# A two-layer decoder kernel: queries before values, constants in three loads, the latent drain reordered, the shared expert in one product, the mask built in attention turns

## The diff under test

The load of the constants becomes three: the identity first, the cosines and head masks after the first two batches, the causal mask's values after the first weights; the lower-triangle part is no longer loaded. For the first batch the query product is put ahead of the value product (`f2` after `f3`). The causal mask's copy for the latent attention is made after the first turn. In the turn that drains the latent attention, TensorE computes the weighted sum ahead of the router's logits and of the second part of block 0's product, and a part of block 1's product moves to the end of that turn; VectorE and ScalarE follow that order. After each mixture some batches are normalised by ScalarE (two of eight after the first, four of eight after the second) and VectorE keeps the rest. The three steps of the token mask move from the end of the first mixture into three attention turns. In the second mixture the shared expert's gate and up columns stand side by side in one product, whose lower 64 rows give the gate and upper 64 rows the up part; its later steps work on 64 rows, and products and residual additions around it are put in another order. The weights of block 0 are laid out on the host to match.

```diff
     RULE0 = Phase("rule0", dict(lg_e=1, r1=1, r2=1, r3=8, r4=1, r5=1, r6=1, cb=1, cbt_ps=2, cbt_sb=2), turns=1)
-    MOE0 = Phase("moe0", dict(bst=8, bag=8, bve=2, bpw=2, x_out=8), turns=1)
+    MOE0 = Phase("moe0", dict(bst=8, bag=8, bve=2, bpw=2, nb=2, x_out=6, x_act=2), turns=1)
...
                                 cbt_ps=1, cbt_sb=1), turns=GROUPS)
-    MOE1 = Phase("moe1", dict(bst=8, bag=8, bve=2, bpw=2, x_out=8), turns=1)
+    MOE1 = Phase("moe1", dict(bst=8, bag=8, bve=2, bpw=2, nb=2, x_out=4, x_act=4), turns=1)
...
+        SHARES = {"moe0": ((2, 3, 4, 5, 6, 7), (0, 1)), "moe1": ((2, 3, 4, 5), (0, 1, 6, 7))}
+        def normalised_to(eng, ph, n):
+            for s, batches in zip(("x_out", "x_act"), SHARES[ph.name]):
+                k = sum(1 for b in batches if b < n)
+                if k:
+                    wait(eng, ph, s, 0, k)
...
         def _(sp):
-            sp.dma_start(CONST[:, :], t_in["consts"]).then_inc(s_cst, 16)
+            sp.dma_start(CONST[:, 0:C_TRI], t_in["consts"][:, 0:C_TRI]).then_inc(s_idn, 16)
             sp.dma_start(X[:, 0:2, :], t_in["x"].rearrange("b t d -> t b d")[:, 0:2, :]).then_inc(s_x0, 16)
+            sp.dma_start(CONST[:, C_COS:C_END], t_in["consts"][:, C_COS:C_END]).then_inc(s_cst, 16)
...
             weights("a")
+            sp.dma_start(CONST[:, C_NEG:C_COS], t_in["consts"][:, C_NEG:C_COS]).then_inc(s_cneg, 16)
...
             for i in range(0, NB, 2):
-                wait(sp, MOE1, "x_out", 0, i + 2)
+                normalised_to(sp, MOE1, i + 2)
...
+                if i == 0:
+                    act.wait_ge(s_cst, 16)
...
                     act.wait_ge(s_dn, u - 1)
-                act.activation(hidh[half][:, :], hidm[half][:, :], ACT.Copy).then_inc(s_hh, 1)
+                rows = rows_of(u) if isinstance(u, int) else slice(0, P)
+                act.activation(hidh[half][rows, :], hidm[half][rows, :], ACT.Copy).then_inc(s_hh, 1)
...
                     act.wait_ge(s_hid, u - 1)
-                act.activation(sil[half][:, :], T[half][:, :], ACT.Silu).then_inc(s_sil, 1)
+                if isinstance(u, int) and u in (16, 17):
+                    act.activation(sil[half][HI, :], T[half][LO, :], ACT.Silu).then_inc(s_sil, 1)
+                else:
+                    act.activation(sil[half][:, :], T[half][:, :], ACT.Silu).then_inc(s_sil, 1)
...
                     load_table(ACT.Silu, 5)
-                    silu(0, 0)
...
                     outputs(*before)
+                if draining:
+                    silu(0, 0)
...
-            walk(turn, act, start, rule, experts, readout=readout)
+            def last(ph):
+                for h in range(2):
+                    if ph is MOE0 and h:
+                        return
+                    wait(act, ph, "nb", 0, h + 1)
+                    for i in [n for n in SHARES[ph.name][1] if n // GB == h]:
+                        act.activation(X[:, i, :], S[:, i * D:i * D + D], ACT.Identity, scale=rstd8[:, i:i + 1],
+                                       bias=nb8[:, i:i + 1]).then_inc(sems["x_act"], 1)
+            walk(turn, act, start, rule, experts, last, readout=readout)
...
             dve.memset(awake[:, :], 0.0).then_inc(s_awake, 1)
-            dve.wait_ge(s_cst, 16)
+            dve.wait_ge(s_idn, 16)
             dve.tensor_copy(identb[:, :], ident).then_inc(s_init, 1)
-            dve.tensor_copy(negb[:, :], CONST[:, C_NEG:C_NEG + P]).then_inc(s_init, 1)
...
+                def shared_product(half, u):
+                    dve.wait_ge(s_gu, issued(u))
+                    dve.wait_ge(s_sil, issued(u))
+                    dve.wait_ge(s_hid, u - 1 - half)
+                    dve.tensor_tensor(hid0[half][HI, :], T[half][HI, :], sil[half][HI, :], ALU.mult).then_inc(s_h0, 1)
...
                     later = not isinstance(u, int) or u >= 2
+                    rows = rows_of(u) if isinstance(u, int) else slice(0, P)
                     dve.wait_ge(s_gu, issued(u))
-                    if name == "moe0" and not later:
+                    if isinstance(u, int) and u in (16, 17):
+                        if half == 0:
+                            shared_product(0, 16)
+                            shared_product(1, 17)
+                    elif name == "moe0" and not later:
...
                         other = T[half]
-                    dve.tensor_tensor(hid[half][:, :], hid0[half][:, :], other[:, :], ALU.mult).then_inc(s_hid, 1)
+                    dve.tensor_tensor(hid[half][rows, :], hid0[half][rows, :], other[rows, :], ALU.mult).then_inc(s_hid, 1)
...
                         dve.wait_ge(s_hh, u - 1)
-                    dve.tensor_scalar(hidm[half][:, :].bitcast(I32), hid[half][:, :].bitcast(I32), HIGH, None,
+                    dve.tensor_scalar(hidm[half][rows, :].bitcast(I32), hid[half][rows, :].bitcast(I32), HIGH, None,
...
                         dve.wait_ge(s_dn, u - 1)
-                    dve.tensor_tensor(hidl[half][:, :], hid[half][:, :], hidm[half][:, :], ALU.subtract).then_inc(s_hl, 1)
+                    dve.tensor_tensor(hidl[half][rows, :], hid[half][rows, :], hidm[half][rows, :], ALU.subtract).then_inc(s_hl, 1)
...
                 def normalise(h):
-                    wait(dve, ph, "bpw", 0, h + 1)
-                    for i in range(4 * h, 4 * h + 4):
+                    for i in [n for n in SHARES[ph.name][0] if n // GB == h]:
...
                                           ALU.subtract, ALU.mult).then_inc(sems["x_out"], 1)
+                def shift(h):
+                    wait(dve, ph, "bpw", 0, h + 1)
+                    dve.scalar_tensor_tensor(nb8[:, group(h)], in0=bag8[:, group(h), 0], scalar=-1.0, in1=rstd8[:, group(h)],
+                                             op0=ALU.mult, op1=ALU.mult).then_inc(sems["nb"], 1)
...
                         dve.bn_stats(bst8[:, i, :], S[:, i * D:i * D + D]).then_inc(sems["bst"], 1)
+                    if h:
+                        shift(0)
...
                     dve.tensor_scalar(bve8[:, 4 * h:4 * h + 4], bag8[:, 4 * h:4 * h + 4, 1], EPS, None, ALU.add).then_inc(sems["bve"], 1)
-                    if h:
-                        normalise(0)
+                normalise(0)
+                shift(1)
                 normalise(1)
-                if ph is MOE0:
+            def token_mask(step):
+                if step == 0:
...
                     dve.tensor_copy(MK[:, :, :].rearrange("p b t -> p (b t)"), MKU[:, :].bitcast(U8)).then_inc(s_init, 1)
+                if step == 1:
...
                     dve.tensor_reduce(VALID[:, :], MK[:, :, :], AX_X, ALU.max)
+                if step == 2:
...
                         x_out(*old)
+                    if before and not now:
+                        start(MOES["moe1"])
...
                     logits(*router(older))
-                if before and before[0] is MLA0 and not now:
-                    shared_hidden()
...
                     divided(*before)
+                if before and before[0] is MLA0 and not now:
+                    divided(*before)
+                    shared_hidden()
...
                     divided_in_blocks(*before)
-                elif before and not latent_order(now, after):
+                elif before and not latent_order(now, after) and before[0] is not MLA0:
...
                     early_block(now[1] - 3)
+                if now == (ATTN0, 0):
+                    dve.wait_ge(s_cneg, 16)
+                    dve.tensor_copy(negb[:, :], CONST[:, C_NEG:C_NEG + P]).then_inc(s_init, 1)
...
                     centred(now[1])
+                if now in MASK_TURNS:
+                    token_mask(MASK_TURNS.index(now))
+            MASK_TURNS = ((ATTN0, NB - 1), (XATTN0, NB - 2), (XATTN0, NB - 1))
...
                         keep_awake(OB[:, :], 11)
-                    wait(pe, MOE0, "x_out", 0, i + 1)
+                    normalised_to(pe, MOE0, i + 1)
...
                     pe.wait_ge(s_sil, issued(u))
+                    if u in (16, 17):
+                        pe.wait_ge(s_h0, u + 1)
...
                     pe.wait_ge(s_hl, u + 1)
+                    rows = rows_of(u) if isinstance(u, int) else slice(0, P)
...
                         tok = 4 * half + t
-                        ins = parts3(S[:, D * tok:D * tok + D], [h_[half][:, t * P:t * P + P] for h_ in (hidh, hidl)],
-                                     [b[slot][:, 512:768] for b in (blkh, blkl)],
+                        ins = parts3(S[:, D * tok:D * tok + D], [h_[half][rows, t * P:t * P + P] for h_ in (hidh, hidl)],
+                                     [b[slot][rows, 512:768] for b in (blkh, blkl)],
...
                     wait(pe, XATTN1, "exp", 0, GROUPS)
-                    if j % 2 == 0:
-                        wait(pe, RULE1, "cbt_sb", j // 2, 1)
+                    if j == 0:
+                        wait(pe, RULE1, "cbt_sb", 0, 2)
...
                     wait(pe, RULE1, "sg_e", 0, GROUPS)
-                    gate_up(1, u0 + 1, 0, 0)
```

(66 more changed lines are left out.)

## The computation

```python
x = _layernorm(x + _L0_attn_ref(x, ...))          # difference attention, 16 heads
x = _layernorm(x + _L0_xattn_ref(x, ctx_2048, ...)) # cross attention
x = _layernorm(x + _L0_ffn_ref(x, ...))           # latent attention, then 1 shared + 7 experts, top 2
x = _layernorm(x + _L1_attn_ref(x, ...))          # attention on normalised feature maps
x = _layernorm(x + _L1_xattn_ref(x, ctx_2048, mask_BxS2_bk0)) # masked read of the context
x = _layernorm(x + _L1_ffn_ref(x, ...))           # 1 shared + 64 experts, top 8
...
def _L1_ffn_ref(hidden_states, ...):
    shared = jnp.dot(silu(jnp.dot(h, shared_gate_w.T)) * jnp.dot(h, shared_up_w.T), shared_down_w.T)
    shared = sigmoid(jnp.dot(h, shared_expert_gate_w.T)) * shared
    ...
```

## Where the time went without the edit

| what | value |
|---|---|
| time, median of 3 runs | 727.55 us (725.46 to 729.47) |
| the profiled execution's own time | 726.33 us |
| its span in the trace | 724.2 us |
| PE (TensorE) busy | 677.4 us, 94% |
| PEld (weight load) busy | 552.0 us, 76% |
| DVE (VectorE) busy | 536.9 us, 74% |
| ACT (ScalarE) busy | 322.6 us, 45% |
| POOL (GpSimd) busy | 85.3 us, 12% |
| PE busy in 0 to 20 us | 14.96 us |
| PE busy in 330 to 360 us | 25.62 us |
| PE busy in 400 to 440 us | 35.48 us |
| PE busy in 440 to 700 us | 260.00 us |
| PE busy in 700 to 724.2 us | 14.58 us |

### One profiled run, no edit

How to read it: one execution, slowest core, us unless ns; L and a number is a source line. 1 busy time by engine, 2 the same in 40 slices (tenths; PEclk the granted TensorE clock), 3 DMA queues, 4 the chain that set the end, 5 groups by cost and what they waited for, 6 DMA issues and landing times.

```text
span 724.2 us, 15842 instructions
## 1 busy us (share of the span) xinstructions
PE 677.4 (94%) x5747; PEld 552.0 (76%) x5747; DVE 536.9 (74%) x1068; ACT 322.6 (45%) x617; POOL 85.3 (12%) x127
## 2 busy tenths in 40 slices
PE   7999899999999889997997889999999999999994
PEld 4777778877788668884555667888888888888884
DVE  2688667778887666778698686777777777777776
ACT  2443456664554553332665463333343333343331
POOL 0000111112343410001243110000000000000001
PEclk9999999999999999999999999999999999999999
DMA  8600000000000003301000103134443334433321
GB/s 279 232 2 2 2 1 24 24 3 2 1 2 2 2 0 101 131 33 44 1 2 2 44 0 95 53 103 122 118 113 101 101 103 120 120 113 101 101 80 59
DMA packets 19331, 46.03 MB, mean 64 GB/s; under 512 B 2950, under 2 KB 7174, under 8 KB 19279
## 3 DMA queue, kind: packets, MB, share of 16 engines
q1 hardware_dynamic: 19278, 45.31, 21.0%
HBM read 43.96 MB, written 1.35 MB: 63 GB/s over the span
## 4 chain that ended last, share of the span: by engine, by line
PE 75%; DVE 14%; ACT 5%; issue 4%; POOL 1%; DMA 1%; SPq 0%; DVEq 0%; ACTq 0%; POOLq 0%
PE T L1540 24%; PE S L1540 23%; PE OB L1540 13%; PE M L1540 10%; DVE mxp L1160 1%; ACT mv L650 1%; PE S L1743 1%; DVE moved L1169 1%; PE OB L1774 1%; DVE X L1368 1%; DVE fm L1060 1%; DVE OU L1185 1%; PE M L1575 1%; DVE bst L1375 1%; DMA w_o<-in_w_o 1%
## 5 line engine op out<-in xcount | busy, mean ns | idle before, releaser
L778 ACT ACTIVATE hidh<-PT 128x512 fp32r<-128x512 f32 x82 | 52.1, 635 | 116.0 <-DVE PT L1345 116.0
L1540 PE MATMUL S<-blkl,hidh 128*128 128x256 f32 x328 | 93.1, 284 | 2.7 <-DVE hidl L1350 2.7
L1540 PE MATMUL S<-blkh,hidl 128*128 128x256 f32 x328 | 92.8, 283 | 0.0
L1540 PE MATMUL S<-blkh,hidh 128*128 128x256 f32 x328 | 92.8, 283 | 0.0
L784 ACT ACTIVATE SM<-T 128x512 f32<-128x512 f32 x82 | 48.9, 597 | 93.9 <-PE T L1540 93.9
L1160 DVE TENSOR_REDUCE mxp<-S 128x8 f32<-128x1024 f32 x48 | 56.6, 1221 | 16.3 <-PE S L1540 16.3
L1540 PEld LDWEIGHTS S<-blkl,hidh 128*128 128x128 f32 x328 | 62.6, 191 | 6.4 <-ACT hidh L778 3.1
L1540 PEld LDWEIGHTS S<-blkh,hidh 128*128 128x128 f32 x328 | 62.6, 191 | 3.2 <-issue 0.2
L1540 PE MATMUL T<-HTl,blkh 128*128 128x512 f32 x164 | 64.1, 391 | 0.0
L1540 PE MATMUL T<-HTh,blkl 128*128 128x512 f32 x164 | 63.8, 389 | 0.0
L1540 PE MATMUL T<-HTh,blkh 128*128 128x512 f32 x164 | 63.8, 389 | 0.0
(11 more groups left out here) (278 smaller groups left out, 1488.7 us busy)
## 6 DMA issues: line engine op xcount, KB each, us to landing
PR<-route_w SPq DMA_DIRECT2D x62, 256.0 KB, 3.8
blk<-in_blocks SPq DMA_DIRECT2D x41, 384.0 KB, 3.9
PR<-route_w SPq DMA_DIRECT2D x6, 512.0 KB, 3.9
CTXT<-in_ctxT SPq DMA_DIRECT2D x1, 1024.0 KB, 8.9
CTX<-in_ctx SPq DMA_DIRECT2D x1, 1024.0 KB, 11.6
out<-X SPq DMA_DIRECT2D x4, 256.0 KB, 2.2
X<-in_x SPq DMA_DIRECT2D x1, 768.0 KB, 7.1
w_qk<-in_w_qk SPq DMA_DIRECT2D x2, 256.0 KB, 3.9
```

The lines of the kernel that those rows point to most:

```text
L778: act.activation(hidh[half][:, :], hidm[half][:, :], ACT.Copy).then_inc(s_hh, 1)
L1540: return pe.matmul(out_, lhsT, rhs, start=start, stop=stop, **kw)
```

## On the chip

The edit saved 1.1% of the run time.

The changed kernel takes 719.78 us (median of 4 runs, 719.09 to 720.07) against 726.51 us (725.46 to 729.47) of the kernel before: a ratio of 0.9891, 95% interval 0.9867 to 0.9914. The profiled execution's span is 717.3 us instead of 724.2.

The account below looks back on a forecast made before the run. TensorE, busy 94% of the span, was taken to set the pace of the second layer's experts; 1.2 + 1.2 + 2.6 - 0.4 + 3.2 + 1.3 = 9.1 us off 727.55 gave 718.5 us, range 714.5 to 723.

Parts of the forecast that it names:

- The start: First products of the kernel: with the queries first, the scores begin about a microsecond sooner, inherited by every later turn; 1.2 us gained.
- The hand-over: First mixture to second layer's attention: two batches go to ScalarE and the mask leaves; 2.6 of 3.3 us gained.
- The mask's price in the turns: Attention turns set by TensorE and ScalarE: the mask's 2.4 us reappear on VectorE; 0.4 us charged.
- The entry into the second mixture: Shared block loses two products, other work moves into waiting time: some 4.5 us off, 1.3 back; 3.2 us gained.
- The residuals: Entry into the second mixture: two residuals, about 0.86 us each, move into time that waits for the gating rule.
- The longer wait: Entry into the second mixture: the broadcast now waits for the shared product as well; 1.3 us come back.
- The drain: End of latent attention: weighted sum moves ahead, a half product fills the gap in the last token's router path; 1.2 us gained.
- The end: End of the kernel: eight normalisations in a row become four on each of two engines, second reciprocal root exposed; 1.3 us gained.

## Looking back

### Why the prediction was right or wrong

The changed kernel is about 7 us faster, 719.78 us against 726.51, mainly because two things left the chain that sets the end. The token mask's three steps no longer stand between the first mixture and the second layer's attention: with them put back alone, the stretch from the mixture's statistics to the first feature map took 9.45 us instead of 7.07. And the shared expert of the second mixture needs one product of six matmuls for each half instead of two: twice 1.38 us left TensorE's unbroken chain there, as much as the stretch from the gating weights to the end of that mixture gained (2.79). With the two products put back, the second lengthened the chain by 1.36 us; the first ran at the half rate in that profile and is put at about 1.2, an estimate. Smaller parts are about 0.5 us from ScalarE normalising two batches after the first mixture, 0.8 from the drain of the latent attention, 0.6 from the end and 0.6 from VectorE splitting a weight block in a turn where it would wait. Against these stands a start that lost 2.5 us in the profile; and 1.7 us of the difference between the two profiles are falls of the clock in the kernel before.

- **Direction right, size partly by luck.** Forecast 718.5 us (714.5 to 723), measured 719.78; forecast gain 9.1 us, measured 6.7. The sum holds because errors cancel: it counted a gain at the start that was a loss, and did not count 2.3 us in the second layer's attention.
- **The start failed.** The forecast gave 1.2 us for putting the first queries ahead of the first values. With the constants in one load and the queries first, the first maxima came at 12.89 us, against 13.22 with the old order and the old load, so the order by itself is good for about 0.3 us, little more than the 0.26 us by which two profiles of the old start differ. The step overlooked that the query product then waits 1.20 us for ScalarE to read the key product out of the same bank, and that the value product still stands ahead of the scores. And it missed the load. With the constants in three loads the lambdas moved back one place in the queue, from 4.8 us to between 4.5 and 6.6, and the product that waits for them can open a gap in TensorE's first work. In three of the five profiles with this start that gap was 0.95 to 2.02 us and the products behind it ran at the half rate; in the other two it was 0 and 0.69 us and they ran at the full one. In the profile of the changed kernel the start lost 2.5 us. That the gap holds up the rise of the rate is read from this order of the profiles and was not tested by a change of the gap alone; an eighth product of zeros ahead of it went with a gap of 0.44 us and the full rate, in one profile.
- **The hand-over's size held.** Forecast 2.6 us, measured 2.9. The mask is 2.4 of them and the normalisations 0.5. The forecast kept 0.7 us back for a wait of the feature map on the query-key product. No such wait shows: the feature map follows VectorE's normalisations directly, and what came onto the chain is the second group's reciprocal root (1.02 us).
- **The mask's price in the turns was zero**, not 0.4: the stretch with the three turns took 315.75 us with the mask in them and 315.80 without.
- **The entry into the second mixture came near, 2.8 against 3.2, by two errors that nearly cancel.** The forecast counted 4.5 us off the stretch that bounds, two products and two residual additions, less 1.3 for a longer wait of the broadcast. The two products are the 2.8. The residuals, some 1.7 us, gained nothing: TensorE's idle time in this place was 0.53 and 0.27 us before, the first of which is still there (0.55), and they now stand on its chain. The longer wait did not come either: TensorE starts behind the gating rule at 429.74 us and works on without a wait into the broadcast at 434.47.
- **The drain was mis-sized**, 0.8 against 1.2. Moving the weighted sum and a half product filled one wait for the last token's router path (0.83 us before). The wait for the transposed router input stayed (0.72 before, 0.78 after), because the half product was not put between the transposition and the product that needs it, and the wait behind the weighted sum stayed too (0.72 and 0.81).
- **The end was mis-sized**, 0.6 against 1.3. The normalisations did end 1.28 us earlier, counted from the first statistics (6.31 us after, 7.59 before). What the forecast left out is the stores. The last two pairs of batches now become ready together, at 713.9 and 714.05 us, and the last store's issue ends 0.80 us behind the last normalisation instead of 0.39; from the last normalisation to the end of the span it takes 3.25 us instead of 2.56. The remaining 0.3 us of that difference is not explained.
- **Not counted at all:** moving VectorE's first split of the second mixture's weights gained 0.6 us, and 1.7 us of the difference between the two profiles are two stretches in the kernel before where the granted clock was about 0.5, at 341 to 345 us and at 393 to 397. Whether the change makes such falls rarer is open. The granted clock over a whole execution was 0.980 to 0.995 in 16 runs of the kernel before and 0.990 to 0.997 in 8 of the changed one, but a wait of 3.0 us left the clock at 1.00 with the mask put back, where one of 3.1 us was followed by 0.56 before.

One and the same start gave a first key product of 1.91 us in one profile of the changed kernel and of 1.16 us in another. The Trainium skill, page "TensorE: Matmul & The Clock Gate", section "Part 1: The HAM clock gate", says that the gate's activity window runs freely and is not reset when a kernel starts, so that one kernel shows different numbers of slow products from run to run. The two profiles are in line with it, but they also differ in the wait ahead (0.95 and 0.69 us), so they do not tell the two causes apart.

### What to carry to other kernels

On an engine that works without a break, count only what is removed; what is moved pays only where the trace shows idle time at the new place. A forecast of a new order has to follow the buffers as well: a product that is ready early still waits for the engine that reads its bank. Before a load is split to bring its first part earlier, look at who waits for the load that is pushed back a place, and whether the gap it opens stands ahead of TensorE's first products. Cut both traces at the same instructions and compare stretches: a sum that comes out right can hide a loss of 2.5 us beside a gain that nobody planned.

### What the runs showed of the hardware that was not expected

- The granted clock fell to about 0.5 for some microseconds in places that differ between executions of the same code: at 418 to 425 us in one profile of the changed kernel, nowhere before 710 us in another. One such fall cost 0.8 to 3.2 us.
- No long wait had to come first. TensorE's longest wait in the 5 us ahead of the fall was 0.78 us at 418 us (the changed kernel), 1.44 us at 245 us (with the eighth product of zeros) and 1.71 us at 393 us (the kernel before). All three waits stand as long in the first profile of the changed kernel, which kept 1.00 there.
- A wait of 3.1 us was followed by the half rate in the kernel before, and one of 3.0 us at the same place by the full rate with the mask put back.
- The first products can run at half rate (1.91 against 1.16 us for eight matmuls) while the granted clock is recorded as 1.00 for that stretch.
- The 4 KB of lambdas, fourth in the queue behind three loads, were used anywhere between 4.46 and 6.59 us; third behind two larger loads they were used at 4.77 to 4.80 us in all three profiles.
